# Ten expert blocks a chunk in one order table: one Gelu event, routed copies on ScalarE, and a last stage with three buffers

**Profiler page.** The page is one execution under the profiler, slowest core; times in us unless marked ns, Lnnn a source line. Parts: engine busy times, 40 slices in busy tenths (PEclk is TensorE's granted clock), DMA queues, the critical chain, the costliest instruction groups (busy, mean ns, idle before and its releaser), DMA issues.

```text
span 3514.4 us, 54895 instructions
## 1 busy us (share of the span) xinstructions
PE 3018.5 (86%) x18212; PEld 2191.7 (62%) x18212; DVE 3110.4 (89%) x3117; ACT 2722.7 (77%) x4698; POOL 2637.7 (75%) x1380
## 2 busy tenths in 40 slices
PE   6947889898999999898989899989999898989810
PEld 4636666676666666666667666667666666766500
DVE  4767999998989999998999899999999899989635
ACT  4826888888878888888888888888888888888611
POOL 1107888788878888887888787988888788878443
PEclk9968999999999999999999999999999999999965
DMA  5633233433334333433344333433443334433378
GB/s 187 254 138 109 85 102 118 138 126 113 114 123 133 118 110 113 161 115 110 116 138 129 114 109 126 142 115 108 126 144 111 112 117 139 132 114 98 107 275 304
DMA packets 190905, 469.66 MB, mean 134 GB/s; under 512 B 19776, under 2 KB 20288, under 8 KB 186407
## 3 DMA queue, kind: packets, MB, share of 16 engines
q1 hardware_dynamic: 179111, 428.49, 37.3%
q0 software_dynamic: 11520, 37.76, 3.4%
HBM read 385.42 MB, written 80.75 MB: 133 GB/s over the span
## 4 chain that ended last, share of the span: by engine, by line
PE 48%; DVE 26%; issue 14%; ACT 6%; DMA 4%; POOL 1%; DVEq 1%; SPq 0%; POOLq 0%; ACTq 0%
DVE h L1028 19%; PE hT L1235 11%; PE FP L1189 8%; PE hT L1241 6%; PE hT L1257 3%; PE FP L1241 3%; DVE yacc L1038 3%; PE FP L1209 3%; ACT ch L780 2%; PE hT L1114 2%; PE FP L1203 2%; PE FP L1187 2%; PE FP L1216 1%; PE FP L1198 1%; DMA out<-s_sb 1%
## 5 line engine op out<-in xcount | busy, mean ns | idle before, releaser
L594 POOL TENSOR_TENSOR dbx<-spl,bbc 128x1024 f32<-128x1024 f32 x1024 | 2400.6, 2363 | 435.5 <-DVE h L1028 422.8
L1028 DVE TENSOR_TENSOR_SCAN h<-dA,state,dbx 128x512 f32<-128x512 f32 x2048 | 2478.3, 1263 | 121.1 <-ACT dA L774 59.6
L774 ACT ACTIVATE dA<-sp,A 128x512 f32<-128x512 f32 x2048 | 1406.9, 688 | 295.2 <-DVE h L1028 286.0
L780 ACT ACTIVATE ch<-hT,cc 128x512 f32<-128x512 f32 x1536 | 1039.4, 677 | 173.1 <-PE hT L1235 86.7
L1235 PE MATMUL hT<-eye_sb,h 128*128 128x128 f32 x6144 | 953.4, 279 | 94.6 <-ACT ch L780 88.2
L1235 PEld LDWEIGHTS hT<-eye_sb,h 128*128 128x128 f32 x6144 | 729.4, 143 | 316.3 <-ACT ch L780 254.2
L1241 PEld LDWEIGHTS hT<-eye_sb,ch 128*128 128x128 f32 x4096 | 476.3, 143 | 338.4 <-issue 185.7
L1241 PE MATMUL hT<-eye_sb,ch 128*128 128x128 f32 x4096 | 574.2, 278 | 66.3 <-ACT ch L780 64.4
L1038 DVE SCALAR_TENSOR_TENSOR yacc<-hT,cc,yacc 128x512 f32<-128x512 f32 x504 | 370.4, 735 | 52.3 <-PE hT L1235 52.3
L1257 PE MATMUL hT<-eye_sb,h 128*128 128x128 f32 x2048 | 345.7, 280 | 23.4 <-DVE h L1028 19.7
L1189 PE MATMUL FP<-wgu,xgT 128*128 128x512 f32 x640 | 318.4, 600 | 0.0
(11 more groups left out here) (191 smaller groups left out, 2052.7 us busy)
## 6 DMA issues: line engine op xcount, KB each, us to landing
bbc<-bt_scratch SPq DMA_DIRECT2D x512, 256.0 KB, 3.8
wgu<-in_ew SPq DMA_DIRECT2D x160, 512.0 KB, 3.8
wd<-in_ew SPq DMA_DIRECT2D x80, 512.0 KB, 3.9
y_scratch<-yo SPq DMA_DIRECT2D x80, 256.0 KB, 4.6
sw<-in_ew SPq DMA_DIRECT2D x32, 512.0 KB, 3.5
h<-in_x SPq DMA_DIRECT2D x8, 1024.0 KB, 9.6
spl<-u_scratch SPq DMA_DIRECT2D x32, 256.0 KB, 3.8
sp<-d_scratch SPq DMA_DIRECT2D x32, 256.0 KB, 4.0
```

The source lines that it names most:

```text
L594: pool.tensor_tensor(dbx[:, k % 2, at, :], spl[:, at, :], bbc[:, k, :].unsqueeze(1).to_broadcast([P, 2, T]), ALU.mult).then_inc(dbx_done, 1)
L774: act.activation(dA[g % 2][:], sp[:, g, :], ACT.Exp, scale=A[:, g, n % NS:n % NS + 1])\
L780: act.activation(ch[:, s - 1, :], hT[0 if s == 3 else s - 1][:], ACT.Copy, scale=cc[:, c * TS + s, q:q + 1]).then_inc(ch_done, 1)
L1028: dve.tensor_tensor_scan(h[:, n % 2, g, :], dA[g % 2][:], dbx[:, n % 2, g, :], state[:, g, begin:begin + 1], ALU.mult, ALU.add).then_inc(s ...
```

**Timings so far.**

| | us |
|---|---|
| measured, median of three (3510.4 to 3517.83) | 3513.77 |
| profiled execution, its own time | 3516.33 |
| its span in the profile | 3514.4 |
| VectorE (DVE) busy | 3110.4 (89%) |
| TensorE (PE) busy | 3018.5 (86%) |
| ScalarE (ACT) busy | 2722.7 (77%) |
| GpSimd (POOL) busy | 2637.7 (75%) |

**Task.**

```python
xn = layernorm(x)
# recurrent part, on layernorm(xn) * norm_w + norm_b
proj  = xn2 @ x_proj_w.T;  delta = softplus(proj[:, :128] @ dt_proj_w + dt_proj_b)
h = exp(delta * A) * h + delta * B * xn2;  y = sum over 64 states of h * C     # for every token in order
s = (y + xn * D_param) @ out_proj_w.T
# expert part, on xn
expert(x) = (gelu(x @ gate + gb) * (x @ w1 + b1)) @ w2 + b2
f = xn + shared_0(xn) + shared_1(xn) + sum over top 2 of p_e * expert_e(xn)
out = x + s * silu(f)
```

**Change tried.** Two tables, `USUAL` for seven chunks and `FINAL` for the last, give the order of the turns, each with a gap in slots and how many parts go into one slot. `gu` is a ring of eleven blocks, so that one Gelu event a chunk (two in the last chunk) covers the blocks filled since the event before; a piece is made for each side of the ring's end. The down products run one chunk behind the gates, ten blocks a chunk; chunk 0 has none, and the last chunk also does its own ten. ScalarE instead of VectorE copies `rdown` to `yo`. The row indices of gathers are read in place and no longer copied. In the last stage the `Fori` loops are written out, f, s and the rows have three buffers, the last chunk's f and s stay in SBUF, chunk c + 1 is weighed before chunk c is finished, and the last chunk goes in quarters.

```diff
...
-ORDER = [("y",), ("w",), *routed(0, 0), ("s", 0), *routed(0, 1), ("s", 1), ("s", 2), *routed(0, 2), ("s", 3),
-         ("gate", 0, 0), *routed(0, 3), ("gate", 0, 1), ("gate", 1, 0), *routed(0, 4)[:3], ("gate", 1, 1), ("rgate", 0, 4),
-         *routed(1, 0), ("up", 0, 0), ("up", 0, 1), *routed(1, 1), ("up", 1, 0), ("up", 1, 1), *routed(1, 2),
-         ("sdown", 0), *routed(1, 3), ("sdown", 1), ("sdown", 2), *routed(1, 4), ("sdown", 3)]
-SIZE = {"y": 1, "w": 1, "hid": 1, "rdown": FT, "tok": 1, "rgate": 1 + G, "s": G, "gate": G, "up": G, "sdown": 1 + SH * FT}
-GAPS = [3, 1, 0, 0, 0, 0, 1, 0, 1, 0, 0, 0, 2, 1, 1, 0, 1, 1, 0, 1, 1, 0, 1, 1, 0, 1, 0, 2, 0,
-        0, 0, 1, 0, 0, 2, 0, 1, 0, 1, 0, 2, 0, 0, 2, 0, 1, 0, 0, 0, 0, 1, 0, 1, 0, 0, 0, 0, 1]
...
+RING = BPC + 1
+BY_DVE = ("up", "sdown")
+SIZE = {"y": 1, "w": 1, "hid": 1, "rdown": FT, "tok": 1, "rgate": 1 + G, "s": G, "gate": G, "up": G, "sdown": 1 + SH * FT,
+        "skip": 1, "gelu": 0}
+USUAL = [
+    (0, 1, "tok", 0), (0, 1, "rgate", 0), (0, 1, "hid", 0), (1, 1, "rdown", 0), (1, 1, "y"), (0, 1, "tok", 1),
+    (0, 1, "rgate", 1), (0, 1, "hid", 1), (1, 1, "rdown", 1), (1, 1, "w"), (0, 1, "s", 0), (2, 1, "hid", 2),
+    (0, 1, "rdown", 2), (0, 1, "tok", 2), (2, 1, "s", 1), (1, 1, "s", 2), (0, 1, "s", 3), (1, 1, "rgate", 2),
+    (1, 1, "hid", 3), (0, 1, "tok", 3), (1, 1, "rgate", 3), (1, 1, "gate", 0, 0), (0, 1, "gate", 0, 1),
+    (2, 1, "tok", 4), (1, 2, "rgate", 4), (0, 1, "skip", 1), (0, 1, "gate", 1, 0), (0, 1, "rdown", 3),
+    (0, 1, "hid", 4), (0, 1, "rdown", 4), (0, 1, "gate", 1, 1), (1, 1, "tok", 5), (5, 1, "gelu", 0),
+    (2, 1, "up", 0, 0), (0, 1, "hid", 5), (1, 1, "rgate", 5), (0, 1, "tok", 6), (0, 1, "up", 0, 1),
+    (0, 1, "up", 1, 0), (1, 4, "up", 1, 1), (1, 1, "rdown", 5), (0, 1, "hid", 6), (1, 1, "rdown", 6),
+    (0, 1, "rgate", 6), (0, 1, "sdown", 0), (0, 1, "hid", 7), (3, 1, "tok", 7), (1, 1, "rgate", 7),
+    (0, 1, "sdown", 1), (0, 2, "rdown", 7), (0, 1, "skip", 2), (0, 1, "hid", 8), (0, 1, "tok", 8),
+    (1, 1, "rgate", 8), (0, 1, "rdown", 8), (2, 1, "hid", 9), (0, 1, "tok", 9), (1, 1, "rgate", 9),
+    (1, 1, "rdown", 9), (1, 1, "skip", 3), (1, 1, "sdown", 2), (0, 1, "sdown", 3),
+]
...
+FINAL = [
+    (0, 1, "y"), (2, 1, "w"), (0, 1, "hid", 0), (0, 1, "tok", 0), (0, 1, "s", 0), (0, 1, "rgate", 0), (0, 1, "s", 1),
+    (0, 1, "rdown", 0), (0, 1, "hid", 1), (0, 2, "rdown", 1), (0, 1, "tok", 1), (0, 1, "gate", 0, 0),
+    (0, 1, "hid", 2), (0, 1, "rdown", 2), (0, 1, "rgate", 1), (0, 1, "tok", 2), (0, 1, "rgate", 2), (0, 1, "hid", 3),
...
+    (0, 1, "hid", 9), (0, 1, "rdown", 9), (0, 2, "up", 1, 0), (1, 3, "up", 1, 1), (0, 1, "skip", 1),
+    (4, 1, "gelu", 1), (0, 2, "sdown", 0), (2, 1, "hid", 10), (0, 1, "rdown", 10), (0, 1, "hid", 11),
+    (0, 2, "rdown", 11), (0, 1, "sdown", 1), (0, 1, "hid", 12), (0, 1, "rdown", 12), (1, 1, "hid", 13),
+    (0, 1, "rdown", 13), (0, 1, "hid", 14), (0, 1, "rdown", 14), (0, 1, "sdown", 2), (0, 1, "hid", 15),
+    (0, 1, "rdown", 15), (0, 1, "hid", 16), (0, 1, "sdown", 3), (0, 1, "skip", 2), (0, 1, "rdown", 16),
+    (0, 1, "hid", 17), (1, 2, "rdown", 17), (0, 1, "hid", 18), (1, 2, "rdown", 18), (0, 1, "hid", 19),
+    (0, 1, "skip", 3), (1, 1, "rdown", 19),
+]
...
+class Plan:
+    def __init__(self, table):
+        self.order, self.end = [], {}
+        self.pe, self.act, self.dve, self.pool, self.sp = {}, {}, {}, {}, {}
+        free, latest, product = 0, (0, 1), (0, 0)
+        for gap, dense, *turn in table:
+            turn = tuple(turn)
+            kind = turn[0]
+            self.order.append(turn)
+            if kind == "gelu":
+                q, place = divmod(latest[0] * 4 + latest[1] - 1 + gap, 4)
+                assert q < NS
+                self.act.setdefault((q, place + 1), []).append(turn)
+                product = max(product, (q + 1, 0))
+                continue
+            at = free + gap
+            for k in range(SIZE[kind]):
+                self.pe.setdefault(at + k // dense, []).append((turn, k))
+            last = self.end[turn] = at + (SIZE[kind] - 1) // dense
+            free = last + 1
+            q, j = divmod(last, 3)
+            place = ((q, 2), (q, 3), (q + 1, 1))[j]
+            if kind in BY_DVE:
+                self.dve.setdefault((q, j + 2), []).append(turn)
+            elif kind != "skip":
+                self.act.setdefault(place, []).append(turn)
+                latest = max(latest, place)
+            if kind == "hid":
+                self.pool.setdefault(max(product, (1, 0)), []).append(turn)
+                product = (q + 1, 0)
+            if kind == "tok":
+                self.pool.setdefault((q + 1, 1), []).append(turn)
+            if kind == "rdown":
+                self.sp.setdefault(q + 1, []).append(("wd", *turn))
+                self.sp.setdefault(q + 2, []).append(("yo", *turn))
+            if kind == "rgate" or kind in ("gate", "up") and turn[2] == FT - 1:
+                self.sp.setdefault(q + 1, []).append(turn)
+        assert free <= NS * 3
+        q = self.end[("y",)] // 3
+        for at, what in ((2, "f"), (q + 1, "xT"), (9, "xn"), (self.end["s", TS - 1] // 3 + 2, "s")):
+            self.sp.setdefault(at, []).append((what,))
+usual, final = Plan(USUAL), Plan(FINAL)
+plans = [usual] * (CHUNKS - 1) + [final]
...
-    return batch(turn, c) * NB + turn[2]
+    return (c - (turn[0] in ("hid", "rdown"))) * BPC + turn[1]
...
-        return [("y",)] + [(kind, 0, j) for j in range(NB) for kind in ("hid", "rdown")]
-    return [t for t in ORDER if c or not (t[0] in ("y", "s") or t[0] in ("hid", "rdown") and t[1] == 0)]
+        return [("y",)]
+    return [t for t in plans[c].order if t[0] not in ("skip", "gelu") and (
+        c or not (t[0] in ("y", "s") or t[0] in ("hid", "rdown") and block_of(t, c) < 0))]
...
+for c in range(CHUNKS):
+    top, shared = gated, False
+    for turn in plans[c].order:
+        if turn[0] == "rgate":
+            top = block_of(turn, c) + 1
+        shared = shared or turn == ("gate", SH - 1, FT - 1)
+        if turn[0] == "gelu":
+            begin, size = gated % RING, top - gated
+            PIECES[c, turn] = [(a, b) for a, b in ((begin, min(begin + size, RING)), (0, begin + size - RING)) if a < b]
+            count += len(PIECES[c, turn])
+            for v in range(gated, top):
+                GELUS[v] = count
+            gated = top
+            if shared and c not in GELU_OF:
+                GELU_OF[c] = turn
...
@@ -168,7 +220,7 @@
         tri_sb = sb("tri_sb", [P, P])
         ones_sb = sb("ones_sb", [P, P])
         iota_sb = sb("iota_sb", [P, P])
-        gu = sb("gu", [P, NB, 2 * F])
...
@@ -201,7 +253,7 @@
         spl = sb("spl", [P, G, T])
         yacc = sb("yacc", [P, 2, DIM])
...
-        idx4 = sb("idx4", [P, 2, TOPK, TS], U32)
...
+        x4 = as_tokens(wgu[:], "p a b c"), as_tokens(hid[:], "p a b c")
+        f4 = spl[:], bbc[:], gu[:, TS:2 * TS, :]
+        s4 = dbx[:, 0], dbx[:, 1], x0T[:]
+        r4 = (sp[:], gu[:, 0:TS, :]), (h[:, 0], h[:, 1]), (zT[:], as_tokens(cc[:], "p a b"))
         eq, cand, aff2, pos = (dbx[:, 0, i, :].rearrange("p (t e) -> p t e", e=E) for i in range(4))
         O = [bbc_flat[:, j * T:(j + 1) * T].rearrange("p (t e) -> p t e", e=E) for j in range(TOPK)]
...
@@ -493,67 +551,55 @@
                         sp.wait_ge(dbx_done, (c * NS + q) * 2 + 2)
                         load_b(row, q % NPI)
...
+            def load_f(c):
+                sp.dma_start(f4[c % 3], f_v[c + 1]).then_inc(f4_in[c % 3], 16)
+            def load_s(c):
+                sp.dma_start(s4[c % 3], s_v[c + 1]).then_inc(s4_in[c % 3], 16)
+            sp.wait_ge(bank_filled, ORD[LAST, ("rgate", BPC - 1)] + 1)
+            load_x(0)
+            sp.wait_ge(f_out, LAST * 16)
+            sp.wait_ge(s_out, LAST * 16)
+            sp.wait_ge(dbx_done, CHUNKS * (NS * 2))
+            load_f(0)
+            load_f(1)
             for q in range(4):
-                for what in SP_AT.get(NS + q, ()):
-                    task(CHUNKS - 1, what)
-            sp.wait_ge(bank_freed, ORD[CHUNKS - 1, ("sdown", TS - 1)] + 1)
-            sp.dma_start(f_v[CHUNKS], xn0[:]).then_inc(f_out, 16)
...
             sp.wait_ge(scan_done, CHUNKS * UNITS + HEAD)
-            load_f(0, 0)
...
+            load_s(0)
+            load_s(1)
+            sp.wait_ge(bank_filled, ORD[LAST, ("sdown", TS - 1)] + 1)
+            load_x(1)
+            sp.wait_ge(product_done, BLOCKS)
+            load_f(2)
             sp.wait_ge(bank_filled, ORD[CHUNKS, ("y",)] + 1)
-            load_s(0, 0)
-            for j in range(2, NB):
-                flush(j)
-            sp.wait_ge(s_kept, TS)
-            sp.dma_start(s_v[CHUNKS], s_sb[:]).then_inc(s_out, 16)
-            load_s(1, 1)
-            sp.wait_ge(s_out, CHUNKS * 16)
-            load_x(1, 1)
...
-            def phase4(c, cp, p, more=True):
-                sp.wait_ge(o4_done, c + 3)
```

(240 more changed lines are left out.)

80 lines of the change are left out of this document (29 added, 51 removed).

**After the run.** The edit saved 2.6% of the run time.

The changed kernel took 3424.38 us (median, 3423.56 to 3425.02) beside 3514.85 us for the kernel before on the same chip: a ratio of 0.9743, 95% interval 0.9727 to 0.976, or 90 us less.

What follows compares the result with a forecast made beforehand. In the scan stretch VectorE and TensorE were both nearly full, so neither alone set the pace; the last stage was priced by bytes moved. Sum: 3514 - 32 + 8 - 75 = 3415 us, given as 3415 us, between 3378 and 3450 us.

Steps and rivals of the forecast that it cites:

- Copies: Scan stretch: ten copies into yo a chunk, 6.7 us, move from VectorE to ScalarE; half counted, as TensorE is nearly full.
- Gelu event: Scan stretch: one longer event a chunk instead of two saves VectorE 1 or 2 us of dA waits, before halving.
- Middle stage as a sum: Scan stretch: copies and Gelu event, some 8 us a chunk, halved to 4 us: 32 us less over eight chunks.
- Last chunk: Last chunk's ten extra blocks cost TensorE 19.8 us; first chunk's five and idle time give some back: net plus 8 us.
- End after the last scan: After the last scans: gathers start 50 us sooner, then 45 MB take 123 us at 366 GB/s: 75 us less.
- The rival: Scan stretch: TensorE waits on its single expert bank, some 12 us a chunk; near 3530 us; chance of slower 0.03.

**Why the prediction was right on the whole, and where some of its terms were not.**

The time of 3424 us lay in the range of 3378 to 3450 us, 9 us from the 3415 us that were forecast. The main cause of the measured 90 us is the usual chunk of the scan stretch, that is, one of the first seven of eight: 378.8 us before, 371.1 us after, 54 us over seven chunks. The blocks that moved from behind the scans into the last chunk bring a net 15 us (49 us less behind the scans, 34.6 us more in the chunk), and the last stage 21.5 us.

The gain of the usual chunk is two things of about equal worth. With the routed copies put back on VectorE, and nothing else, the changed kernel took 3452.9 us; with the second Gelu event put back, 3454.2 us; with both, 3482.1 us, and a usual chunk of 378.9 us, just what it was before. So in the new order copies and event are all of it, and they add up; the new order alone brings nothing there, though the copies bring more in it than in the old one.

- **Copies, right.** The prediction counted half of the 6.7 us of copies a chunk, since TensorE is nearly as busy as VectorE. They are worth 3.7 us in a chunk with ten of them (3.2 us as a mean of seven chunks, the first of which has none): over the seven chunks VectorE's busy time fell by 33.3 us and the length by 22.1 us. On the kernel before alone the move brought less, 15 us in all.
- **Gelu event, mis-sized.** The step was that one longer event instead of two saves 1 or 2 us of VectorE's waits, from a row in which ScalarE's dA ends only 7.6 us of them; halved with the copies, under 1 us a chunk went into the sum. The event put back costs 4.4 us a chunk. The row was read too low: the longest stall of the chunk, 6.5 us, stood beside it under TensorE's name, but it too ends with ScalarE coming back from Gelu. The trace speaks against halving it, too: TensorE stands still in the event as well (3.47 us in the event of the changed kernel), so it does not hold back what VectorE gains there. From the kernel before to the changed one, stalls of 6.50 and 2.72 + 0.51 us a chunk became one of 5.98 us, 3.8 us less. With the event put back in the new order the stalls were 4.92 and 3.54 us, 2.5 us more than the single one; the rest of the 4.4 us is mostly in smaller waits.
- **Middle stage as a sum.** 32 us were forecast for eight chunks. Measured are 54 us in seven.
- **Last chunk, mis-sized the other way.** Net plus 8 us was forecast: some 20 us of TensorE's time for the ten blocks moved in, less what the first chunk gets back for five and what idle time takes. The last chunk takes 403.1 us instead of 368.5 us, 34.6 us more. Without its ten extra blocks it takes 386.3 us: 16.8 us are their price, as TensorE's busy time falls by 19.3 us with them gone, so that part was sized well. The first chunk gave back nothing to speak of: with copies and second event put back, it took 369.5 us from its first scan to that of the next chunk, without any down products, and 369.6 us before, with five blocks of them. What the sum lacked is the last chunk's own order of turns: without the ten blocks this chunk is still 22.7 us longer than a usual one of the changed kernel (394.5 against 371.8 us from first scan to the end of the last), while in the kernel before the two were alike (378.7 and 379.1 us). Its second Gelu event is not the reason by its stall: VectorE's scan waits only 0.82 us there. Some 15 of the 22.7 us show as VectorE waiting for TensorE's hT, 22.8 us without the blocks against some 8 us in a usual chunk; which turns of the order cause it was not tried and stays open.
- **End after the last scan, near.** 75 us were forecast, 70.7 us measured (204.7 to 134.0 us). From the last scan to the first gather the kernel before took 53.5 us (3309.7 to 3363.2), the changed one 4.3 us (3288.5 to 3292.8): 49 us for the blocks that no longer lie behind the scans. From the first gather on, 151.2 us became 129.7 us. The prediction took 123 us at 366 GB/s, the rate of the busiest stretch; the stage's mean is 342 GB/s. (Gathers from 3312 us and 123 us more give 3435 us; it was written as near 3440 us, which hid 5 of these 7 us.) The Trainium skill (DMA: Bandwidth & Descriptors, "Specifications") puts the limit of HBM for one core at about 358 GB/s; the stage's mean lies under it, but the busiest stretch before slightly above, and there the measurement decides. When the loads were made to wait for the stores again, the kernel took 3435.9 us and the stage 8 us more.
- **The rival** was that TensorE would wait on its single expert bank for ScalarE's late copies, by 12 us a chunk. In the whole scan stretch ScalarE waited 2.1 us for the store of yo, once, and TensorE 0.7 us for the bank behind each of two such copies; ScalarE also waited 21.4 us in all for the down products that it was to copy. All of TensorE's waits for the bank behind ScalarE's copies come to 15.0 us, against 12.4 us before.

That the forecast came so near is in part luck, as two misses nearly cancel: the middle stage gave 22 us more than forecast, the last chunk took 27 us more.

**What to carry to other kernels.**

When the engine of the recurrence is fed by another through two small buffers, an event with its two table loads stalls it for most of its length: here 6.50 us of 7.0 us, 2.72 us of 4.6 us, and 5.98 us of 8.1 us, from the first load to the end of the next dA. Merging two events is worth what the second stall costs, less what the first grows by: the event was worth 4.4 us a chunk here. Add up such a stall over all names that a wait is put down to, by looking at what the feeder did in that time, before pricing it. Work moved from behind a loop into its last turn is not free: here 49 us were taken off the end, and the last chunk grew by 34.6 us, so price that chunk alone and not as an average one.

**What the runs showed of the hardware that was not expected.**

- A table switch shows as 1283 ns between two ScalarE instructions, with at most 0.02 us on either side, and no drain beyond it; 1280 columns of gelu take 1.27 us.
- The merged event has 1.2 us more of gelu and a shorter stall of VectorE (5.98 us) than the first event before (6.50 us), because VectorE still had scans in hand for 2.2 us after the event began (to 1583.56 us), against 0.6 us before (to 1611.24 us); what an event costs depends on where in the step it falls. The last chunk's second event, with two table loads from 3164.7 us on, held a scan up for 0.82 us only.
- A store of out takes longer in the changed kernel. In the chain that ended last it is 10.6 to 12.4 us before and 14.0 to 16.8 us here:

```profile
3355.45 14.02 DMA out<-wgu
3369.90 16.79 DMA out<-hid
3387.12 14.52 DMA out<-wgu
```

Loads of f and s beside it are not shown to be the reason. With those loads held back until the store had landed it was not shorter but longer:

```profile
3340.87 16.41 DMA out<-hid
3358.81 19.96 DMA out<-wgu
3380.29 18.92 DMA out<-hid
```

The stage as a whole is shorter than before in both.
